# One projection stage for q, k and v, with a ctx scale per chunk, in a transformer layer kernel; attention's reciprocal four steps on

## The edit

`project` takes the place of both stages. In each chunk TensorE makes four tiles of q, four of v and four of k, in a ring of three PSUM banks, with the transposes of the next x chunk and of one weight tile between v and k. ctx is loaded once. Each of its chunks has its own scale, from its own largest magnitude: VectorE reduces it, TensorE turns the column and spreads the maximum, VectorE works out the scale. The scales of the weights are made one or two at a time as they are needed, with two slots for them instead of four; the first two and last two chunks stand outside the loop. The maxima of q, k and v are taken as before. x's two fp16 parts have one buffer instead of two. k, q and v are stored from the SyncE queue. In attention VectorE's reciprocal stands after tile 1 of step 3 instead of after tile 5 of step 2.

```diff
--- before.py
+++ after.py
-def project_queries(nc, s_mark, s_pe0, s_top, x, ctxT, wq, wk, wv, wo, bq, ident_in, qT_s, w_hi, w_lo, wo_hi, wo_lo, w_inv, q_max, ctx_max):
...
-def project_context(nc, s_mark, s_pe0, s_top, ctxT, bk, bv, w_inT, w_out, ident_in, ident16_in, kT_s, v_s, w_hi, w_lo, w_inv, ctx_max,
-                    k_max, v_max, win16, win_high, wout16, wout_high):
+def project(nc, s_mark, s_pe0, s_top, x, ctxT, wq, wk, wv, wo, bq, bk, bv, w_inT, w_out, ident_in, ident16_in, qT_s, kT_s, v_s,
...
+        RING = 3
+        OUTS = 2 * G + CT
+        w32 = m.sb("w", [P, 2, KD, D])
+        w_hi, w_lo = m.sb("w_hi", [P, 3, KD, D], F16), m.sb("w_lo", [P, 3, KD, D], F16)
...
+        acc, tr, small = m.ps("acc", [P, RING, CH]), m.ps("tr", [P, KD, CH]), m.ps("small", [P, CH])
+        turned, spread = small[:, 0:CH // 2].bitcast(F16), small[:, CH // 2:CH]
...
+            def top_down(index, n):
+
+                dve.wait_ge(s_pe0, index * 2 + 1)
+                dve.tensor_reduce(tops[0:n, 0:1], spread[0:n, 0:P], axis=AX.X, op=ALU.max).then_inc(s_top, 1)
+                dve.wait_ge(s_top, index * 2 + 1)
+                dve.tensor_scalar(tops[0:n, 1:1 + n], ident[0:n, 0:n], tops[0:n, 0:1], None, ALU.mult).then_inc(s_top, 1)
...
+            def x_low(n):
+                if not (isinstance(n, int) and n == 0):
+                    dve.wait_ge(s_acc, n * OUTS - (OUTS - G))
+                for k in range(KD):
+                    dve.wait_ge(s_xhi, n * KD + k + 1)
+                    dve.scalar_tensor_tensor(x_lo[:, k, :], tr[:, k, :], LN_SCALE, x_hi[:, k, :], ALU.mult, ALU.subtract).then_inc(s_xlo, 1)
...
+            def ctx_top(n, c):
+                dve.wait_ge(s_c[c], (n - c) * 8 + 16)
+                dve.tensor_reduce(c_top[:, :], cx[:, c, :, :], axis=AX.XY, op=ALU.max, apply_absolute_value=True).then_inc(s_ctop, 1)
+
+            def ctx_scale(n, c, first):
+                dve.wait_ge(s_pe0, past(n) * 2 + 2 if not first else 2 * 2 + 2)
+                done = [0]
+
+                def ctx_link(ins):
+                    done[0] += 1
+                    ins.then_inc(s_cs, 1)
+                    dve.wait_ge(s_cs, n * 5 + done[0])
+
+                power_scales(dve, ctx_link, sc[:, c, 0:1], sc[:, c, 1:2], spread[:, P:P + 1])
+                which = slice(2, 3) if first else slice(1, 3)
+                dve.tensor_scalar(sc[:, c, which.start + 1:which.stop + 1], w_inv[:, which], sc[:, c, 1:2], None, ALU.mult).then_inc(s_cs, 1)
...
+            def values(n, c, i, t):
+                if t == 0:
+                    dve.wait_ge(s_vs[c], i * 16 + 16)
+                    dve.wait_ge(s_cs, n * 5 + 5)
+                dve.wait_ge(s_acc, n * OUTS + (G + t + 1))
+                dve.scalar_tensor_tensor(vo[:, c, t, :], acc[:, (G + t) % RING, :], sc[:, c, 3:4], bias_v[:, :], ALU.mult, ALU.add).then_inc(s_v, 1)
...
+                else:
+                    k_top(n - 1, 1 - c)
+                    if not last:
+                        ctx_top(n + 1, 1 - c)
+                        statistics(n + 1, 1 - c)
+                    w_in_tile(n, c, i)
+                    if not last:
+                        shifts(n + 1)
+                    q_top(n, c)
+                    values(n, c, i, 0)
+                    if not last:
+                        top_down(past(n + 1), 1)
+                    values(n, c, i, 1)
+                    if not last:
+                        ctx_scale(n + 1, 1 - c, False)
+                    w_out_tile(n, c)
+                    values(n, c, i, 2)
+                    values(n, c, i, 3)
+                    if not last:
+                        x_low(n + 1)
+                        ctx_low(n + 1, 1 - c)
+                v_top(n, c)
+                running(n)
+
+            chunks(dve, chunk)
...
+            def ctx_high(n, c):
+                act.wait_ge(s_cs, n * 5 + 5)
+                if not (isinstance(n, int) and n < 2):
+                    act.wait_ge(s_acc, n * OUTS - OUTS)
+                act.activation(c_hi[:, c, :, :], cx[:, c, :, :], ACT.Identity, scale=sc[:, c, 0:1]).then_inc(s_chi, 1)
...
+                if not (isinstance(n, int) and n < 2):
+                    act.wait_ge(s_qm, n - 1)
+                    act.wait_ge(s_km, n)
+                    act.sem_inc(s_mark, 1)
...
                     for g in range(G):
+                        queries(n, c, i, g)
+                        if g == 2 and not last:
+                            deviation(n + 1)
+                    if not last:
+                        normalise(n + 1, 1 - c)
+                        ctx_high(n + 1, 1 - c)
+                        x_high(n + 1)
+                    w_in_turned(n)
+                    for g in range(G):
+                        keys(n, c, i, g)
+
+            chunks(act, chunk)
...
+            def top_across(index, src, n):
+                pe.transpose(spread[0:n, 0:P], src, ident[:, :]).then_inc(s_pe0, 1)
+
+            def top_back(index, n):
+                pe.wait_ge(s_top, index * 2 + 2)
+                pe.matmul(spread[:, P:P + n], ones[0:n, :], tops[0:n, 1:1 + n], start=True, stop=True).then_inc(s_pe0, 1)
...
+            def queries(n, g):
+                if g < 3:
+                    pe.wait_ge(s_k, n * G + (g + 2))
+                else:
+                    pe.wait_ge(s_q, n * G + 1)
+                three_products(pe, acc[:, g % RING, :], lambda part, k: part[:, 0, k, g * P:(g + 1) * P],
+                               lambda part, k: part[:, k, :], (w_hi, w_lo), (x_hi, x_lo)).then_inc(s_acc, 1)
+
+            def values(n, c, t):
+                if t < 3:
+                    pe.wait_ge(s_q, n * G + (t + 2))
+                else:
+                    pe.wait_ge(s_v, n * CT + 1)
+                three_products(pe, acc[:, (G + t) % RING, :], lambda part, k: part[:, c, k, t * P:(t + 1) * P],
+                               lambda part, k: part[:, 2, k, :], (c_hi, c_lo), (w_hi, w_lo)).then_inc(s_acc, 1)
+
...
+            def w_in_turn(n, c, last):
+                pe.wait_ge(s_wi, n + 3)
+                pe.wait_ge(s_wd, n + 2)
+                if not last:
+                    pe.wait_ge(s_cs, n * 5 + 10)
+                for k in range(KD):
+                    last = pe.transpose(turned[:, k * P:(k + 1) * P], wi_int[:, c, k * P:(k + 1) * P], ident16[:, :])
+                last.then_inc(s_wt, 1)
+
...
+            def chunk(n, c, i, first, last):
+                pe.wait_ge(s_xlo, n * KD + 2 * KD)
+                if first:
+                    for g in range(G):
+                        queries(0, g)
+                        if g == 2:
+                            pe.wait_ge(s_ctop, 1)
+                            pe.wait_ge(s_ws, 2)
+                            top_across(2, c_top[:, :], 1)
+                    top_back(2, 1)
+                    pe.wait_ge(s_parts, 2)
+                    pe.wait_ge(s_clo, 1)
                     for t in range(CT):
+                        values(0, 0, t)
+                        if t == 0:
+                            pe.wait_ge(s_wtop, 4)
+                            top_across(3, w_top[:, 2:4], 2)
+                        if t == 1:
+                            top_back(3, 2)
+                    transposes(1, 1)
+                    pe.wait_ge(s_parts, 3)
                     for g in range(G):
+                        keys(0, 0, g)
+                        if g == 1:
+                            pe.wait_ge(s_ctop, 2)
+                            pe.wait_ge(s_ws, 3)
+                            top_across(4, c_top[:, :], 1)
+                        if g == 2:
+                            top_back(4, 1)
+                    pe.wait_ge(s_k1, 4 * 16)
+                    w_in_turn(0, 0, False)
+                else:
+                    for g in range(G):
+                        queries(n, g)
+                    pe.wait_ge(s_clo, n + 1)
+                    for t in range(CT):
+                        values(n, c, t)
+                        if t == 0 and not last:
+                            pe.wait_ge(s_ctop, n + 2)
+                            pe.wait_ge(s_wd, n + 2)
+                            pe.wait_ge(s_cs, n * 5 + 5)
+                            top_across(past(n + 1), c_top[:, :], 1)
+                        if t == 1 and not last:
+                            top_back(past(n + 1), 1)
+                    if not last:
+                        transposes(n + 1, 1 - c)
+                    w_in_turn(n, c, last)
+                    for g in range(G):
+                        keys(n, c, g)
+
+            chunks(pe, chunk)
...
                             maxima(base, use(t, p, n), (t + (p < 2)) % 2, (p + 2) % 4, n)
                             if p == 2 and n == 3:
                                 split_max_rows(base, use(t, 2, 3) + 1, blk + 1)
-                            if p == 2 and n == 5:
+                            if p == 3 and n == 1:
                                 reciprocals(blk)
...
```

(285 more changed lines are left out.)

377 lines of the change are left out of this document (67 added, 310 removed).

## The computation

```python
B, S, D, F, H, HD = 8, 1024, 512, 2048, 16, 32
def xattn(q, k, v, Wq, bq, Wk, bk, Wv, bv, Wo, bo):
    qh, kh, vh = (split_heads(t @ W + b) for t, W, b in ((q, Wq, bq), (k, Wk, bk), (v, Wv, bv)))
    logits = einsum('bhqd,bhkd->bhqk', qh, kh) / sqrt(HD) + log(tril * 1e-9 + 1e-9)
    out = einsum('bhqk,bhkd->bhqd', softmax(logits), vh)
    return merge_heads(out) @ Wo + bo

def ffn(x, W_in, b_in, W_out, b_out):
    hidden = gelu(quantize_a16(x) @ quantize_w8_per(W_in, axis=0) + b_in)
    return quantize_a16(hidden) @ quantize_w8_per(W_out, axis=1) + b_out

x = x + xattn(layernorm(x), ctx, ctx, ...)
x = x + ffn(layernorm(x), ...)
```

## The kernel as it stood

| | |
|---|---|
| time, median of 3 | 3824.17 us (3823.2 to 3827.64) |
| the profiled execution: time, span | 3841.79 us, 3839.8 us |
| TensorE matmul busy | 3534.3 us (92%) |
| VectorE busy | 2548.0 us (66%) |
| ScalarE busy | 2154.4 us (56%) |
| GpSimd busy | 1664.1 us (43%) |
| granted TensorE clock, mean | 0.97 |
| moved by DMA | 516.33 MB |

### Its profile

How to read it: one execution, slowest core, us unless ns; L and a number is a source line. 1 busy time by engine, 2 the same in 40 slices (tenths; PEclk the granted TensorE clock), 3 DMA queues, 4 the chain that set the end, 5 groups by cost and what they waited for, 6 DMA issues and landing times. The chain is left out here.

```text
span 3839.8 us, 63125 instructions
## 1 busy us (share of the span) xinstructions
PE 3534.3 (92%) x19257; PEld 1360.0 (35%) x19257; DVE 2548.0 (66%) x3962; ACT 2154.4 (56%) x2499; POOL 1664.1 (43%) x817
## 2 busy tenths in 40 slices
PE   5979996999999999999999999996897999979999
PEld 3434442223222222322323232332443444434444
DVE  6766765767767667677676676764774444467776
ACT  4552222466656666666666666664664555556664
POOL 0000001577767777777767777776662111100000
PEclk9989998899999999999999999998998999989999
DMA  5754454123131322313222231323884544466562
GB/s 197 236 192 166 164 180 136 41 77 84 56 82 55 81 72 70 81 56 81 60 74 73 68 81 56 81 69 116 300 281 172 197 185 193 186 272 239 214 245 109
DMA packets 221127, 516.33 MB, mean 134 GB/s; under 512 B 38284, under 2 KB 72332, under 8 KB 194192
## 3 DMA queue, kind: packets, MB, share of 16 engines
q1 hardware_dynamic: 188724, 414.03, 33.5%
q10 hardware_dynamic: 32256, 100.67, 6.8%
HBM read 276.58 MB, written 186.14 MB: 121 GB/s over the span
## 5 line engine op out<-in xcount | busy, mean ns | idle before, releaser
L752 DVE TENSOR_REDUCE p_half_max<-p_scores 128x1 f32<-128x512 f32 x2096 | 1335.4, 685 | 531.5 <-PE p_scores L868 490.2
L716 POOL TENSOR_TENSOR p_pair_sum<-p_probT 128x1024 f32<-128x1024 f32 x512 | 1203.8, 2351 | 557.0 <-ACT p_probT L840 557.0
L840 ACT ACTIVATE p_probT<-p_scoresT 128x1024 f32<-128x1024 f32 x1024 | 1014.1, 1024 | 577.5 <-PE p_scoresT L888 289.0
L868 PE MATMUL p_scores<-p_kq 96*128 96x512 f16 x2096 | 738.8, 391 | 111.4 <-DVE p_half_max L752 40.9
L888 PE MATMUL p_scoresT<-p_kq 106*128 106x512 f16 x2048 | 645.5, 381 | 0.0
L898 PE MATMUL p_acc<-p_probT,p_v 128*32 128x512 f32 x4112 | 516.3, 609 | 0.0
L868 PEld LDWEIGHTS p_scores<-p_kq 96*128 96x128 f16 x2096 | 163.8, 97 | 881.1 <-DVE p_half_max L752 592.9
L1316 PE MATMUL p_acc<-p_hi,all_win 128*128 128x512 f16 x1024 | 389.9, 381 | 12.2 <-POOL p_lo L1221 12.2
L1316 PE MATMUL p_acc<-p_lo,all_win 128*128 128x512 f16 x1024 | 389.7, 381 | 0.0
L1267 DVE TENSOR_REDUCE p_high<-p_g 128x1 f32<-128x2048 f32 x64 | 146.3, 2286 | 246.8 <-ACT p_g L1298 246.8
L1298 ACT ACTIVATE p_g<-p_acc,p_b_in,p_alpha 128x512 f32<-128x512 f32 x256 | 193.7, 777 | 174.3 <-PE p_acc L1316 174.2
(11 more groups left out here) (183 smaller groups left out, 3960.8 us busy)
## 6 DMA issues: line engine op xcount, KB each, us to landing
h_s<-p_g SPq DMA_DIRECT2D x64, 1024.0 KB, 3.9
p_h<-h_s SPq DMA_DIRECT2D x64, 1024.0 KB, 8.1
p_kq<-p_hi_lo SPq DMA_DIRECT2D x396, 128.0 KB, 2.4
p_x<-x SPq DMA_DIRECT2D x35, 1024.0 KB, 8.4
p_ctx<-ctxT SPq DMA_DIRECT2D x33, 1024.0 KB, 5.4
p_oT<-oT_s SPq DMA_DIRECT2D x36, 512.0 KB, 4.7
p_raw<-kT_s SPq DMA_DIRECT2D x34, 512.0 KB, 4.5
p_raw<-qT_s SPq DMA_DIRECT2D x34, 512.0 KB, 5.5
```

Of the source, the lines that this page charges most:

```text
L716: pool.tensor_tensor(pair_sum[:, p % 2, j:j + 2, :], probT[:, p % 2, j:j + 2, 0, :], probT[:, p % 2, j:j + 2, 1, :], ALU.add).then_inc(s_p ...
L752: dve.tensor_reduce(half_max[:, par, j * 4 + n // 2, n % 2:n % 2 + 1], scores[:, u % 2, :], axis=AX.X, op=ALU.max, negate=True).then_inc(s ...
L840: act.activation(probT[:, p % 2, j, :, :], scoresT[:, j % 2, :, :], ACT.Exp).then_inc(s_exp, 1)
L868: pe.matmul(scores[:, u % 2, :], kq[par][0:QK, 1, j, (t % 2 * 4 + qt) * P:(t % 2 * 4 + qt + 1) * P], kq[par][0:QK, 0, j, half * CH:(half + ...
```

## A guess before measuring

The prediction took TensorE to set the pace in both projection stages, with VectorE the danger. First stage -40 and reciprocal -8 gave -48: 3776 us; no range was given, but the strongest slower case was about 3832 us.

## On the chip

New time over old: 1.0024, so close to no change.

The changed kernel takes 3836.43 us (3832.76 to 3844.57, 14 runs), the kernel before in the same comparison 3827.18 us (3820.49 to 3838.02, 14 runs): ratio 1.0024, 95% interval 1.0014 to 1.0033. It is slower by a quarter of a per cent, where 48 us less were forecast.

A forecast was written before the change was run, and what follows sets the result against it.

The forecast's parts named there:

- the first stage: Both projection stages joined into one: seam -22, earlier start -13, transposes -21, ctx steps +8, first-chunk waits +8; sum -40 us.
- the reciprocal: In attention, VectorE's reciprocal four steps later finds the spread sums landed; 8 us less.
- The strongest way to a slower kernel: New first stage: VectorE's fixed order holds three PSUM banks over 3.5 us in each of 16 chunks; 56 us, about 3832 us.
- TensorE's first product: Start of projection: the first product needs one weight instead of four, so starts 6.2 + 6.9 = 13 us earlier.
- 35.2, less 1.3, plus 0.5: Projection, per chunk: 35.2 us for both stages, 1.3 saved on transposes not awaiting normalised rows, 0.5 added for ctx maximum.
- the steps for the ctx scale: Each projection chunk: a transposed column and a one-column product for the ctx maximum add 0.5 us, 8 in all.
- The waits for weights and scales at the start: First projection chunk: values and keys wait for their weights and scale, an estimated 8 us added.
- a quarter of VectorE's 34.6 us of waits for the sums: Attention: VectorE's 20 waits before the reciprocal hold up TensorE only beyond the score tile in hand; a quarter, 8 us.

## Afterwards

### Why the prediction was wrong

The forecast was 48 us less than before, 3776 us; the kernel came out at 3836.43, 9 us above the kernel before.

**The cause.** The longer first stage moved TensorE's attention loop to a place from which its code is fetched again in every turn. The loop is 1645 instructions and runs 16 turns. In the kernel before it started 167 instructions into a piece of 256 (16 KB), and the fetch came in 4 of the 15 returns to its start; after, it started 212 in, and it came in all 15. Each such turn fetches 9 pieces, TensorE stands still for 2.7 and 1.8 us at the turn's start (40.3 and 27.2 us in 15 times), and it then works for some microseconds at half its clock. With 40 idle instructions (increments of a semaphore that nothing waits for) ahead of the loop, which start it 252 into a piece, no turn fetched, and the changed kernel took 3733.45 us instead of 3836.43. In the kernel before, 44 such instructions put the loop 211 into a piece and it took 3890.55 us; 84 put it 251 in, the good place too, and it took 3838.52. So the place alone is worth 52 us there and 103 here (medians of two chips; 120 by the ratios to before, 108 by the turns of the traces), and the kernel before, in the changed kernel's bad place, has the same stalls with neither the new stage nor the later reciprocal. With both loops in the good place the changed kernel is the faster by 105 us (3733.45 against 3838.52, one chip), some 5 us of it for the longer row of idle instructions.

**The step that failed** is one that the prediction did not write down: its sum had two terms, the first stage (-40) and the reciprocal (-8), and put everything else in attention at nothing. In the traces attention took 44 us more, from first scores to last sums, with the reciprocal's gain already in it. The trace of before had the sign of it, four waits of TensorE on "issue" at a turn's start (12.7 us) and four turns of 122.1 to 124.5 us among others of 119.5 to 121.8, which the prediction left out. The strongest way to a slower kernel was named as VectorE holding the three PSUM banks; that did not occur: TensorE was busy 50.00 of 50 us in the new stage, with VectorE busy 40.59.

The Trainium skill, in "Runtime: NRT & Kernel Launch", section "Instruction fetch mechanics", says that an engine's instruction memory is refilled in blocks of 16 KiB (256 instructions) and that TensorE's holds 128 KiB. It also says that a taken branch to a block outside the current window of two must wait for a DMA. The 16 KB packets of q8 and the waits at each turn's start agree; q14's packets are 8 KB (0.78 MB in 95). With the window of two these runs disagree for TensorE, since from the good place 15 backward branches over 6.4 pieces fetched nothing. The 128 KiB are eight blocks, and the loop lies across eight of them from every start that was run, 167, 211 or 212 as well as 251 or 252. So the number of blocks held does not by itself say why 211 and 212 were fetched anew in every turn and 251 and 252 never, nor why nine pieces came, one more than the loop touches. The runs show that the place decides; the reason stays open, and so does why 167 was disturbed in some turns only.

**The first stage** was forecast at 40 us less and gave 48.5. TensorE's first product moved by 17.0 us instead of 13; the second chunk's transposes (3.67 us), which stood before it, now stand behind the first chunk's values, and that is about the difference. A steady chunk takes 33.57 us, not the 34.4 that the forecast makes of 35.2, less 1.3, plus 0.5. The idle time of both stages went, 1.3 and 0.4 us a chunk, and 35.2 less these is 33.5, so the steps for the ctx scale cost nearly nothing where 0.5 us was forecast. The waits for weights and scales at the start were forecast at 8 us; in the first two chunks TensorE waited 5.56 and 6.12 us, 11.7 together.

**The reciprocal** was forecast at 8 us less and is worth 40 (3773.29 against 3733.45 us, the loop in its good place in both). The forecast took a quarter of VectorE's 34.6 us of waits for the sums, and both the share and the wait were too small. With the early reciprocal and no fetches VectorE waited 62.4 us, and two thirds of it, 41.5 us, came back as TensorE's waits for maxima (it has two score tiles in hand); with the late one TensorE had none. With the code fetched anew in every turn, the kernel with the early reciprocal took 3863.32 us against 3836.43, so there the move gives 13 (by ratios) to 27 us (by medians): the two costs overlap in part.

**The sum.** Stage one -48.5, the reciprocal -13 to -27, and the eleven more fetched turns against them: +9 us in the measured times. In the traces a mean turn went from 121.4 to 124.3 us, 43 us over 15 turns, with the reciprocal's gain in it. That leaves -6, which is the difference of the two spans (3839.8 and 3833.2) but 16 us from the medians' +9; the profiled execution of before lay 14.6 us above its median, and whether its turns run faster in other executions stays open.

**What stays open.** VectorE's own wait on "issue" (25.8 us in 11 turns of the kernel before) is absent from the changed kernel, and q14 fell from 95 to 23 packets with it. That VectorE's code has also moved to a better place fits this, and was not tested alone. It is worth little. With the early reciprocal and no fetches of TensorE in either, the changed kernel took 3773.29 us and the kernel before 3838.52, 65 us more; in the traces attention's first scores stand 54.4 us apart (the first stage, and 84 idle instructions rather than 40), and a turn of attention is 120.3 against 120.8 us, 7 us in 15, though VectorE waits on "issue" in all 15 turns of the one and in none of the other.

### What to carry to other kernels

Code ahead of a long loop moves the loop, and a long loop (1645 instructions here) can be fetched anew in each turn or never, by where it starts; before judging a change, compare the packets of the instruction queues and the waits on "issue" at the loop's head, and try a few idle instructions ahead of it. Judge a small change to the order of work in a kernel free of such stalls: the reciprocal's move was worth 40 us there, and 13 to 27 beside them. Idle instructions cost something too (8.4 us for 84, once), which has to come off what they give. A wait of a helper engine can pass in good part to the bottleneck when the buffer between them is two tiles deep: two thirds here (41.5 of 62.4 us).

### What the runs showed that I had not expected

- The place of a loop of 1645 TensorE instructions: 0 or 135 extra packets of 16 KB, a turn of 117.1 or 124.3 us, 3733.45 or 3836.43 us for the whole kernel.
- A fetch at the loop's start costs more than its two stalls (4.5 us a turn, by 67.5 us in 15): the granted clock falls to 0.50 behind them, and the turn is longer by 7.2 us.
- A third place, 167 instructions into a piece, is unsteady: the kernel before fetched in 4 of 15 turns. In the 11 others VectorE waited on "issue" (25.8 us in all).
